# Asking for a token stream on two DMA queues: even pieces by SyncE, odd pieces by ScalarE

## The chip, the cores and the metric

One Trainium2 chip runs the kernel on 8 cores. Each core has five engines with programs of their own: TensorE (PE in the rows), VectorE (DVE), ScalarE (ACT), GpSimd (POOL) and SyncE (SP). Sixteen DMA engines per core move the data; an engine asks for a transfer with one instruction on its own queue. Each core works on 8 of the 64 batch rows with all the weights, and no core talks to another. The time is the device time of the slowest core, in microseconds (us); smaller is better.

## The reference

A tower of four layers works on `x` of shape (64, 5000). The first step is the tokenizer: 16 experts share one input and one mask, and give 16 tokens of width 128 per batch row.

```
def _L0_tok_ref(x, weight, bias, mask):      # weight (16, 5000, 128), mask (5000, 128)
    W = weight * mask[None, :, :]
    out = jnp.einsum('bg,egp->bep', x, W)
    return out + bias[None, :, :]

h = _L0_tok_ref(x, L0_tok_weight, L0_tok_bias, L0_tok_mask)
h = h + _L0_attn_ref(_layernorm(h, axis=-1), ...)
h = h + _L0_ffn_ref(_layernorm(h, axis=-1), ...)
...                                           # layers L1 to L3: attention and experts each
```

The attention of layer 0 has per token two parts: softmax(Q_f * K_f) * V_f, and a softmax over the 128 x 128 products of Q_t and K_t of one token, applied to V_t. The later layers are left alone by the change. All numbers are f32.

## The kernel before, in words

**The pieces.** The first 4992 of the 5000 input columns are cut into 39 chunks of 128, and the 16 experts into 4 groups of 4. A piece is 3 chunks of one group, 128 partitions x 1536 numbers, 768 KB; only the last 3 chunks of the last group are pieces of one chunk (256 KB). That gives 54 pieces, 39,936 KB, numbered 0 to 53 (list `pieces`, L215 and L216); groups begin at pieces 0, 13, 26 and 39. A piece lies in one of 8 slots of the tile `big`, slot = number modulo 8. The masks (`tok_m`, 2,496 KB) are in SBUF once, in three parts of 3, 9 and 27 chunks (L219): 192, 576 and 1,728 KB.

**Who does what.** SyncE (`tok_sp`, L231) asks for the input columns, the masks and all pieces in the order in which they are used. From piece 8 on it first waits for `tok_used`, that is, until TensorE is done with the piece that was in the slot. After piece 6 it asks for the pack of the first weights. Behind the last piece it asks without a wait for `natf`, two packs of weights and six experts, for what follows. VectorE (`tok_dve`, L256) multiplies each piece by its mask in place (L266) when it has landed, and tells `tok_masked`. TensorE (`tok_pe`, L283) then multiplies the spread input columns by it, 4 matmuls per chunk, and tells `tok_used`. ScalarE only spreads the input columns (L279) in this stage, and then works for the attention.

**What hides in the stream.** When a group of experts is summed, its attention is worked out while the next group's pieces come: after given pieces TensorE (`a0_hidden_pe`, L453), VectorE and ScalarE (`a0_act`, L507) do its steps. ScalarE's order for a group is: the layernorm's root and `gathr`; copies (L514 to L518); `kst` and `v` (L520, L523); eight masked copies (L528); four exponentials (L539); one copy (L544). The last group's attention has no stream to hide in, and stands between the last piece and the first layernorm of the rest.

**Matmuls that only keep TensorE busy.** `keep_warm(n, to)` (L340) multiplies the identity n times into a bank that nobody reads. From piece 12 on it follows each piece, with n of 2 or 3, but in the last group only its first 8 pieces (39 to 46). Three and four more stand in the last group's attention (`a0_pe`, L480).

**Order.** All of it is written out by hand: each engine executes its program in order, and a wait holds back everything that is behind it on that engine. A DMA that an engine asks for stands in the same program.

## Time and profile before

| | us |
|---|---|
| median of three runs | 354.38 |
| the three runs | 354.38, 341.55, 355.67 |
| the profiled execution | 340.91 |
| its span on the slowest core (core 6) | 339.0 |
| spans of the 8 cores | 334.9 to 339.0 |
| stream of pieces in core 6 (first ask to the last group's sum) | 2.1 to 143.8 |

The profiled execution's own time is 1.9 us above its span. The page says, per engine, how long it was busy and what ended its idle time; the chain of waits goes back from the last instruction to what released each step. A row of a timeline gives the start, the length (of a merged row: from the first to the last end), the engine, the line and how many instructions were merged; in brackets stands the idle time before it and who ended it. The granted clock of TensorE is 1.00 at 2.4 GHz and 0.50 at 1.2 GHz. A matmul in f32 shows as two records.

### The profile page before, as it was taken

Reading aid. Unit: us, or ns where it says so; the run is one execution under the profiler, and the core shown is the slowest. Engines: PE = TensorE matmul, PEld = TensorE weight load, DVE = VectorE, ACT = ScalarE, POOL = GpSimd, SP = SyncE. Lnnn points to the kernel's source line nnn. Section 1 sums busy time; section 2 is a strip of 40 time slices with the busy share of each in tenths; the row PEclk is TensorE's granted clock in tenths of the full one; section 3 lists DMA queues with packets and bytes.
Section 4 is the critical chain, followed back from the end, with each engine's and each line's share of the span. In section 5 each row is a group of like instructions: output and inputs, shape, how many; then the busy total and the mean of one; then the engine's idle time right before and its main releaser. Section 6 shows DMA issues by size and latency. Waiting matters only on the chain.

```text
span 339.0 us, 8020 instructions; the slowest of 8 cores (334.9 to 339.0 us)
## 1 busy us (share of the span) xinstructions
PE 292.6 (86%) x3293; PEld 238.1 (70%) x3293; DVE 214.3 (63%) x459; ACT 143.2 (42%) x417; POOL 29.5 (9%) x56
## 2 busy tenths in 40 slices
PE   0326489998999799799999999999999999999997
PEld 0214358666757565565998799658898976889996
DVE  0446787978977896662566776596388868346122
ACT  2000001620440153025674634691568747547663
POOL 2000000000000000000761013072000000000000
PEclk9999999999999999769999999999999999999999
DMA  7999999999999999999473028990006750005870
GB/s 199 316 339 338 336 332 346 326 342 326 334 322 346 330 341 321 325 326 346 136 207 120 3 82 279 317 362 29 2 0 188 247 189 0 4 2 140 290 256 8
DMA packets 16167, 76.72 MB, mean 226 GB/s; under 512 B 1793, under 2 KB 2433, under 8 KB 15490
## 3 DMA queue, kind: packets, MB, share of 16 engines
q1 hardware_dynamic: 16130, 76.20, 68.9%
q8 instruction: 26, 0.43, 0.5%
q14 instruction: 11, 0.09, 0.1%
HBM read 76.13 MB, written 0.07 MB: 225 GB/s over the span
## 4 chain that ended last, share of the span: by engine, by line
PE 57%; DMA 24%; DVE 12%; ACT 3%; issue 2%; SPq 1%; DVEq 0%; ACTq 0%
PE banks L182 56%; DMA big<-tok_w 24%; DVE big L266 4%; DVE big L1464 1%; SPq L229 1%; ACT big L539 1%; PE banks L351 1%; DVE big L1446 0%; DVE stat L314 0%; ACT big L1867 0%; DVE xT L334 0%; ACT big L803 0%; DVE xN L329 0%; DVE y L1468 0%; ACT weights L539 0%
## 5 line engine op out<-in xcount | busy, mean ns | idle before, releaser
L266 DVE TENSOR_TENSOR big<-big,weights 128x1536 f32<-128x1536 f32 (+1 forms) x54 | 91.0, 1698 | 40.8 <-DMA big<-tok_w 39.9
L182 PE MATMUL banks<-weights 128*128 128x128 f32 (+4 forms) x632 | 87.9, 344 | 0.4 <-ACT weights L539 0.4
L182 PE MATMUL banks<-big,side 128*32 128x128 f32 x1248 | 55.2, 321 | 35.9 <-DVE big L266 35.8
L182 PEld LDWEIGHTS banks<-weights 128*128 128x128 f32 (+2 forms) x632 | 64.4, 180 | 23.7 <-issue 22.1
L182 PEld LDWEIGHTS banks<-big,side 128*32 128x32 f32 x1248 | 37.6, 127 | 48.3 <-DVE big L266 31.3
L310 ACT ACTIVATE stat<-stat,eps 128x1 f32<-128x1 f32 x11 | 3.2, 295 | 87.6 <-DVE stat L315 87.6
L182 PE MATMUL banks<-wslot,hid 128*128 128x128 f32 x280 | 36.9, 276 | 0.5 <-DVE zN L835 0.5
L182 PEld LDWEIGHTS banks<-wslot,hid 128*128 128x128 f32 x280 | 33.9, 192 | 0.9 <-ACT big L807 0.6
L182 PE MATMUL banks<-xT,wslot 128*128 128x128 f32 x240 | 31.4, 277 | 0.1
L182 PEld LDWEIGHTS banks<-xT,wslot 128*128 128x128 f32 x240 | 28.9, 192 | 0.5 <-DVE hid L821 0.3
L803 ACT ACTIVATE hid<-banks,weights 128x128 f32<-128x128 f32 x72 | 20.3, 370 | 8.1 <-PE banks L182 8.1
L835 DVE SCALAR_TENSOR_TENSOR hN<-banks,gate,hN 128x128 f32<-128x128 f32 x27 | 9.5, 351 | 22.3 <-PE banks L182 22.0
L539 ACT ACTIVATE weights<-banks 128x1024 f32<-128x1024 f32 x14 | 13.9, 1024 | 17.5 <-PE banks L182 17.5
L182 PE MATMUL banks<-big 64*64 64x64 f32 (+4 forms) x278 | 18.5, 257 | 1.0 <-DVE big L1458 0.4
L182 PEld LDWEIGHTS banks<-big 64*64 64x64 f32 (+2 forms) x278 | 12.8, 138 | 5.6 <-issue 2.6
L928 POOL TENSOR_TENSOR big<-weights,xN 128x1024 f32<-128x1024 f32 x1 | 2.4, 2356 | 158.1 <-DVE xN L329 158.1
L182 PE MATMUL banks<-big,weights 128*128 128x128 f32 (+5 forms) x100 | 13.0, 300 | 0.4 <-ACT big L539 0.2
L803 ACT ACTIVATE big<-banks,weights 128x128 f32<-128x128 f32 x40 | 11.3, 364 | 3.2 <-PE banks L182 3.2
L182 PEld LDWEIGHTS banks<-big,weights 128*128 128x128 f32 (+5 forms) x100 | 10.4, 169 | 3.1 <-issue 1.7
L826 DVE SCALAR_TENSOR_TENSOR hid<-banks,nb,big 128x128 f32<-128x128 f32 x40 | 11.3, 344 | 1.3 <-ACT big L807 1.0
L182 PE MATMUL banks<-weights,big 64*64 64x64 f32 (+6 forms) x104 | 11.2, 267 | 0.8 <-ACT big L1857 0.4
L796 ACT ACTIVATE hid<-banks,weights 128x128 f32<-128x128 f32 x32 | 9.0, 379 | 3.8 <-PE banks L182 3.8
(383 smaller groups left out, 354.3 us busy)
## 6 DMA issues: line engine op xcount, KB each, us to landing
big<-tok_w SPq DMA_DIRECT2D x51, 768.0 KB, 15.8
wslot<-ffn SPq DMA_DIRECT2D x31, 512.0 KB, 5.3
wslot<-ffn SPq DMA_DIRECT2D x8, 384.0 KB, 4.1
side<-ffn SPq DMA_DIRECT2D x5, 512.0 KB, 5.4
weights<-pack SPq DMA_DIRECT2D x1, 2387.5 KB, 17.0
weights<-pack SPq DMA_DIRECT2D x1, 2387.0 KB, 22.0
weights<-pack SPq DMA_DIRECT2D x1, 2052.5 KB, 21.4
weights<-tok_m SPq DMA_DIRECT2D x1, 1728.0 KB, 15.5
```

The source lines that it names most:

```text
L182: return nc.tensor.matmul(o, l, r, start=start, stop=stop, skip_group_check=True, **kw)
L229: sp.dma_start(dst, src).then_inc(S[name], 16)
L266: o.tell(V.tensor_tensor(w, w, m.unsqueeze(2).to_broadcast([128, n, ET, D]), ALU.mult), "tok_masked")
L310: o.step(A.activation(dst, var, ACT.Ln, bias=eps[:, 0:1]))
L351: o.tell(nc.tensor.transpose(bank(7, 0, 128), xN[:, :], W("ident")), "ln_turned")
L539: o.tell(A.activation(ex_of(g, cc), PS[:, b0 * 512:(b0 + 2) * 512], ACT.Exp), "a0_exp")
L796: last = A.activation(hid_slot(x)[:, f * 128:(f + 1) * 128], up(x, f), ACT.Relu, bias=W("f0_b1", 4 * e + f, 4 * e + f + 1))
L803: last = A.activation(dst[:, f * 128:(f + 1) * 128], up(x, f), func, bias=W(name, 4 * e + f, 4 * e + f + 1), scale=-1.0 if k == 2 else 1.0)
L826: last = V.scalar_tensor_tensor(out=hid_slot(x)[:, at], in0=up(x, f), scalar=nb2[:, 4 * e + f:4 * e + f + 1], in1=exp_slot(x)[:, at], op0= ...
L835: o.tell_step(V.scalar_tensor_tensor(out=sink, in0=result(x), scalar=g[:, e:e + 1], in1=sink, op0=ALU.mult, op1=ALU.add), "ffn_sum")
L928: o.tell(Q.tensor_tensor(xb[:, :, :], W("f0_b2").rearrange("p (e d) -> p e d", d=D), xN[:, :].unsqueeze(1).to_broadcast([128, 8, D]), ALU. ...
L1464: o.tell(V.tensor_tensor_scan(quarter(dA[c], q), quarter(dA[c], q), bank(4 + q), 0.0, ALU.mult, ALU.add), "a2_scan")
```

## The change

SyncE asks for the input columns and the even pieces, ScalarE for the first two parts of the masks and the odd pieces. SyncE asks for the third mask part ahead of piece 2, as the second thing behind piece 0. ScalarE asks for pieces 1, 3, 5 and 7 before its table load, and for the others at fixed places of `a0_act`, each behind a wait for its slot. The last two pieces of 3 chunks are six of one chunk, so there are 56 pieces, 39,936 KB as before; the bytes in HBM are laid out to match. SyncE now waits until 48 pieces are used before it asks for `natf` and the packs. TensorE does `keep_warm` also after pieces 47 to 53: two each up to 49, and one each after.

```diff
--- before.py
+++ after.py
@@ -213,7 +213,7 @@
         base = sb("base", [128, D])
         masks = WP[3][:, 0:GC * D]
         pieces = [(g, c, CHUNKS) for g in range(GROUPS) for c in range(0, GC, CHUNKS)]
-        pieces[-1:] = [(GROUPS - 1, c, 1) for c in range(GC - CHUNKS, GC)]
+        pieces[-2:] = [(GROUPS - 1, c, 1) for c in range(GC - 2 * CHUNKS, GC)]
         PIECES = len(pieces)
         first_piece = [min(u for u, p in enumerate(pieces) if p[0] == g) for g in range(GROUPS)] + [PIECES]
         mask_parts = [(0, 3), (3, 12), (12, GC)]
@@ -228,22 +228,33 @@
         def load(sp, dst, src, name):
             sp.dma_start(dst, src).then_inc(S[name], 16)
 
+        def mask_load(eng, k):
+            m0, m1 = mask_parts[k]
+            load(eng, masks[:, m0 * D:m1 * D], a["tok_m"][:, m0 * D:m1 * D], f"mask_loaded{k}")
+
+        def piece_load(eng, u):
+            g, c0, n = pieces[u]
+            if u >= TSLOTS:
+                eng.wait_ge(*done("tok_used", u - TSLOTS + 1))
+            at = 128 * ET * D * (g * GC + c0)
+            load(eng, big(u % TSLOTS * SLOT, n * ET * D), a["tok_w"][at:at + 128 * n * ET * D].rearrange("(p c) -> p c", p=128),
+                 f"tok_loaded{u % TSLOTS}")
+
+        def odd_loads(act, begin, end):
+            for u in range(begin | 1, min(end, PIECES), 2):
+                piece_load(act, u)
+
         def tok_sp(sp):
             load(sp, xcols[:, :], a["tok_x"], "tokx_loaded")
-            for u, (g, c0, n) in enumerate(pieces):
-                s = u % TSLOTS
-                for k, (m0, m1) in enumerate(mask_parts):
-                    if g == 0 and c0 == max(m0 - 2 * CHUNKS, 0):
-                        load(sp, masks[:, m0 * D:m1 * D], a["tok_m"][:, m0 * D:m1 * D], f"mask_loaded{k}")
-                if u >= TSLOTS:
-                    sp.wait_ge(*done("tok_used", u - TSLOTS + 1))
-                at = 128 * ET * D * (g * GC + c0)
-                load(sp, big(s * SLOT, n * ET * D), a["tok_w"][at:at + 128 * n * ET * D].rearrange("(p c) -> p c", p=128),
-                     f"tok_loaded{s}")
+            for u in range(0, PIECES, 2):
+                if u == 2:
+                    mask_load(sp, 2)
+                piece_load(sp, u)
                 if u == 6:
                     load(sp, xrem[:, :], a["tok_xrem"], "pack0")
                     load(sp, natb[:, :], a["a0_natb"], "pack0")
                     load(sp, WP[0][:, :], a["pack0"], "pack0")
+            sp.wait_ge(*done("tok_used", PIECES - 8))
             load(sp, natf[:, :], a["a0_natf"], "natf")
             load(sp, WP[1][:, :], a["pack1"], "pack1")
             load(sp, WP[2][:, :], a["pack2"], "pack2")
@@ -303,6 +314,8 @@
                     pe.wait_ge(*done("pack0", 48))
                 if u >= 12 and u - first_piece[g] < (8 if g == GROUPS - 1 else CHUNKS * GC):
                     keep_warm(3 if u - first_piece[g] < 4 else 2, bank(0 if u - first_piece[g] < 2 else tok_bank(g + 1), 0, 128))
+                elif u >= 12 and u < PIECES - 2:
+                    keep_warm(2 if n > 1 else 1, bank(0, 0, 128))
 
 
         def rstd_act(o, var, eps, dst, name):
@@ -507,9 +520,12 @@
         def a0_act(act, o):
             act.wait_ge(*done("a0_v1ones"))
             for g in range(GROUPS):
+                now = first_piece[g + 1]
+                odd_loads(act, first_piece[g] + 14 if g else 8, now + 6)
                 act.wait_ge(*done("a0_var", g + 1))
                 rstd_act(o, stat[:, 7:8], eps5[:, :], stat[:, 8:9], "a0_rstd")
                 o.tell(A.activation(gathr, W("gath"), ACT.Copy, scale=stat[:, 8:9]), "a0_gathr")
+                odd_loads(act, now + 6, now + 8)
                 act.wait_ge(*done("a0_xt", g + 1))
                 o.tell(A.activation(xt_of(g).rearrange("p (e s b) -> p e s b", e=ET, s=4),
                                     bank(6, 128, 160).rearrange("p (e b) -> p e b", e=ET).unsqueeze(2).to_broadcast([128, ET, 4, BC]),
@@ -522,6 +538,7 @@
                 for h in range(2):
                     o.tell(A.activation(v1_groups[:, 2 * h:2 * h + 2, :, 0].rearrange("p x (e k) -> p x e k", e=2),
                                         v[:, :, h, :].rearrange("p (x e) k -> p x e k", x=2), ACT.Identity, bias=W("a0_vtb")), "a0_v")
+                odd_loads(act, now + 8, now + 10)
                 if g < GROUPS - 1:
                     act.wait_ge(*done("a0_qm", g + 1))
                     for b in range(BC):
@@ -532,6 +549,7 @@
                     act.wait_ge(*done("a0_qm", g + 1))
                     o.tell(A.activation(qmask[:, 3 * D:4 * D], qm, ACT.Copy, scale=W("a0_hot", 3, 4)), "a0_mask_last")
                 for cc in range(4):
+                    odd_loads(act, now + 10 + cc, now + 11 + cc)
                     act.wait_ge(*done("a0_arg", 4 * g + cc + 1))
                     if 4 * g + cc >= 2 and (g < GROUPS - 1 or cc < 2):
                         act.wait_ge(*done("a0_pv", 4 * g + cc - 1))
@@ -2096,6 +2114,10 @@
         @block.scalar
         def _(act):
             o = Teller(act, S["act_step"], S)
+            mask_load(act, 0)
+            odd_loads(act, 0, 2)
+            mask_load(act, 1)
+            odd_loads(act, 2, 8)
             log_exp_tables()
             act.wait_ge(*done("eps", 5))
 
@@ -2263,7 +2285,7 @@
         np.concatenate([w["L3_ffn_re_w1"], w["L3_ffn_se_w1"]]), down(np.concatenate([w["L3_ffn_re_w2"], w["L3_ffn_se_w2"]]))], axis=2)
     tw = w["L0_tok_weight"][:, :rem].reshape(GROUPS, ET, 128, GC, D).transpose(0, 2, 3, 1, 4)
     steps = [(g, c, CHUNKS) for g in range(GROUPS) for c in range(0, GC, CHUNKS)]
-    steps[-1:] = [(GROUPS - 1, c, 1) for c in range(GC - CHUNKS, GC)]
+    steps[-2:] = [(GROUPS - 1, c, 1) for c in range(GC - 2 * CHUNKS, GC)]
     shared["tok_w"] = np.concatenate([tw[g, :, c:c + n].reshape(-1) for g, c, n in steps])
     shared["tok_m"] = w["L0_tok_mask"][:rem].reshape(128, GC * D)
     shared["a0_natf"] = np.concatenate([w[f"L0_attn_W_{n}"].T for n in nat[2:]], axis=1)
```

SyncE's program from its start, before; `big` are the slots, the second number of a size is the columns per partition (1536: a piece of 3 chunks, 512: of one), `weights` the masks and the packs.

```order
L229 DMA xcols<-tok_x 128x312
L229 DMA weights<-tok_m 128x384
L229 DMA weights<-tok_m 128x1152
L229 DMA big<-tok_w 128x1536 x2
L229 DMA weights<-tok_m 128x3456
L229 DMA big<-tok_w 128x1536 x5
L229 DMA xrem<-tok_xrem 128x128
L229 DMA natb<-a_natb 1x640
L229 DMA weights<-pack 128x1197
L229 DMA big<-tok_w 128x1536
L229 DMA big<-tok_w 128x1536 [waits s_tok_used] x43
L229 DMA big<-tok_w 128x512 [waits s_tok_used] x3
```

And SyncE's program after the change:

```order
L229 DMA xcols<-tok_x 128x312
L229 DMA big<-tok_w 128x1536
L229 DMA weights<-tok_m 128x3456
L229 DMA big<-tok_w 128x1536 x3
L229 DMA xrem<-tok_xrem 128x128
L229 DMA natb<-a_natb 1x640
L229 DMA weights<-pack 128x1197
L229 DMA big<-tok_w 128x1536 [waits s_tok_used] x21
L229 DMA big<-tok_w 128x512 [waits s_tok_used] x3
L229 DMA natf<-a_natf 128x384 [waits s_tok_used]
```

The 28 even pieces stay here with the largest mask part and the first pack; `natf` has a wait of its own.

ScalarE's program after the change, where the attention of group 0 hides in group 1's pieces (L527 `gathr`, L530 to L539 the copies and `v`, L545 the masked copies, L557 the exponentials, L562 the last copy):

```order
L527 ACTIVATE gathr<-weights,stat 128x32 [waits s_a0_rstd]
L229 DMA big<-tok_w 128x1536 [waits s_tok_used]
L530 ACTIVATE weights<-banks 128x128 [waits s_a0_xt]
L533 ACTIVATE xT<-banks 128x32
L534 ACTIVATE weights<-banks 128x128
L536 ACTIVATE weights<-banks,weights 128x128 [waits s_a0_kv]
L539 ACTIVATE weights<-banks,weights 128x2x8 x2
L229 DMA big<-tok_w 128x1536 [waits s_tok_used]
L545 ACTIVATE weights<-weights 128x128 [waits s_a0_qm]
L545 ACTIVATE weights<-weights 128x128 x7
L229 DMA big<-tok_w 128x1536 [waits s_tok_used]
L557 ACTIVATE weights<-banks 128x1024 [waits s_a0_arg] x2
```

The three asks are those for pieces 19, 21 and 23; before there was none on this engine, and the other rows stood in the same order.

TensorE's program at the end of the stream, the difference (`big,side` are a piece's matmuls, `weights` 128x128 the keep-warm ones, `natb,ones` a step of the hidden attention):

```order
-L182 MATMUL banks<-big,side 32x128 x36
+L182 MATMUL banks<-weights 128x128 x2
+L182 MATMUL banks<-big,side 32x128 x12
+L182 MATMUL banks<-weights 128x128 x2
+L182 MATMUL banks<-big,side 32x128 x4
+L182 MATMUL banks<-weights 128x128
+L182 MATMUL banks<-big,side 32x128 x4
+L182 MATMUL banks<-weights 128x128
+L182 MATMUL banks<-big,side 32x128 x4
+L182 MATMUL banks<-weights 128x128
+L182 MATMUL banks<-big,side 32x128 x4
```

Keep-warm matmuls stand between the pieces where nothing stood before, and pieces of 4 matmuls follow where one of 12 was.

## Rows read from the trace of the kernel before

**Rows 1.** Cores: span and mean granted clock.

```profile
core 1: 334.9 us, clock 0.995
...
core 3: 338.1 us, clock 0.990
...
core 6: 339.0 us, clock 0.985
```

**Rows 2.** Page: chain by line; costliest group, with idle time and its releaser.

```profile
PE banks L182 56%; DMA big<-tok_w 24%; DVE big L266 4%; DVE big L1464 1%; SPq L229 1%; ACT big L539 1%; PE banks L351 1%; DVE big L1446 0%; DVE stat L314 0%; ACT big L1867 0%; DVE xT L334 0%; ACT big L803 0%; DVE xN L329 0%; DVE y L1468 0%; ACT weights L539 0%
...
L266 DVE TENSOR_TENSOR big<-big,weights 128x1536 f32<-128x1536 f32 (+1 forms) x54 | 91.0, 1698 | 40.8 <-DMA big<-tok_w 39.9
```

**Rows 3.** Stretches of core 6: engines' busy time, granted clock, DMA share, GB/s.

```profile
10.00:130.00 120.00, 95.77 (x1440) 66.96 (x1444) 91.54 (x80) 25.39 (x64) 0.00 (x0) 1.00 1.00 334
...
220.00:226.00 6.00, 6.00 (x15) 2.66 (x14) 5.47 (x7) 6.00 (x21) 3.82 (x4) 1.00 0.97 328
226.00:228.00 2.00, 2.00 (x16) 1.66 (x15) 2.00 (x3) 2.00 (x8) 1.92 (x3) 1.00 0.94 402
```

**Rows 4.** The same of core 1.

```profile
226.00:228.00 2.00, 1.92 (x16) 1.73 (x16) 1.93 (x3) 0.00 (x0) 1.17 (x1) 1.00 0.00 0
```

**Rows 5.** Page: DMA issues, KB each, median us from issue to landing.

```profile
big<-tok_w SPq DMA_DIRECT2D x51, 768.0 KB, 15.8
...
weights<-tok_m SPq DMA_DIRECT2D x1, 192.0 KB, 2.7
```

**Rows 6.** Timeline of SyncE's issues, core 6.

```profile
0.74 0.38 SPq L229 DMA_DIRECT2D xcols<-tok_x  x1
1.18 0.90 SPq L229 DMA_DIRECT2D weights<-tok_m  x2
...
130.85 0.52 SPq L229 DMA_DIRECT2D natf<-a_natf  x1
131.41 1.35 SPq L229 DMA_DIRECT2D weights<-pack  x2
```

**Rows 7.** Stretches of core 6's opening: length, granted clock, DMA share, GB/s.

```profile
2.00:4.00 2.00, 1.00 1.18 242
4.00:6.00 2.00, 1.00 0.78 229
6.00:8.00 2.00, 1.00 0.99 290
8.00:10.00 2.00, 1.00 1.01 341
```

**Rows 8.** Timeline of VectorE at the stream's end and after, core 6.

```profile
139.12 3.56 DVE L266 TENSOR_TENSOR big<-big,weights 128x1536 f32<-128x1536 f32 x4 [0.81 <-DMA big<-tok_w]
143.79 0.30 DVE L314 BATCH_NORM_STATS2 stat<-banks 128x6 f32<-128x128 f32 x1 [1.10 <-PE banks L182]
...
159.49 0.30 DVE L314 BATCH_NORM_STATS2 stat<-banks 128x6 f32<-128x128 f32 x1 [0.65 <-PE banks L182]
```

**Rows 9.** The same, core 1.

```profile
141.67 0.30 DVE L314 BATCH_NORM_STATS2 stat<-banks 128x6 f32<-128x128 f32 x1 [0.55 <-PE banks L182]
155.31 0.30 DVE L314 BATCH_NORM_STATS2 stat<-banks 128x6 f32<-128x128 f32 x1 [0.65 <-PE banks L182]
```

**Rows 10.** The same, core 3.

```profile
143.25 0.30 DVE L314 BATCH_NORM_STATS2 stat<-banks 128x6 f32<-128x128 f32 x1 [0.55 <-PE banks L182]
158.45 0.30 DVE L314 BATCH_NORM_STATS2 stat<-banks 128x6 f32<-128x128 f32 x1 [0.65 <-PE banks L182]
```

**Rows 11.** TensorE in stretches of core 6: busy time, granted clock, DMA share, GB/s.

```profile
139.00:144.00 5.00, 3.30 (x59) 0.57 0.99 304
144.00:150.00 6.00, 5.93 (x21) 0.51 0.97 322
```

**Rows 12.** Stretch of core 3, columns as in rows 3.

```profile
146.00:150.00 4.00, 4.00 (x18) 2.54 (x17) 3.56 (x10) 1.20 (x4) 0.00 (x0) 0.57 1.01 327
```

**Rows 13.** Timeline of core 6: piece 13 on TensorE, then ScalarE's `v` of group 0.

```profile
51.67 1.51 PE L182 MATMUL banks<-big,side 128*32 128x128 f32 x24
...
59.55 0.44 ACT L523 ACTIVATE weights<-banks,weights 128x16 f32<-128x16 f32 x2
```

**Rows 14.** Timeline of core 6: keep-warm matmuls behind a piece.

```profile
122.61 0.94 PE L182 MATMUL banks<-weights 128*128 128x128 f32 x6
```

**Rows 15.** TensorE's waits, core 6, 82 to 113 us: total, times, longest.

```profile
PE banks L182 <- DVE big L266: 2.7, 3, 1.0
```

## The prediction

> **What bounds the kernel now.** I read the cores first: the slowest is core 6 at 339.0 us, core 3 has 338.1 and core 1 334.9 [rows 1]. Then the chain of waits and the costliest groups: 24% of the chain is the transfer of pieces, and VectorE sat idle 39.9 us until a piece landed [rows 2]. Then the stretches: from 10 to 130 us core 6's DMA engines are busy all the time (share 1.00) and bring 334 GB/s, while TensorE is busy 95.77 of 120 us, the rest of it spread over waits [rows 3]. So the stream is bound by bytes: 39,936 KB of pieces, 2,496 KB of masks and 821 KB of columns and first pack are 44.3 MB, and at 334 GB/s they take 132.6 us.
>
> Can a second queue bring them faster? From 226 to 228 us core 6, still on SyncE's one queue, moves 402 GB/s [rows 3]; core 1 moves nothing then [rows 4]. From 220 to 226, while others load too, core 6 has 328. One queue can thus feed the engines 20% faster than they run in the stream; what holds them at 334 is shared with other cores, and a second queue doesn't widen that.
>
> Last I read the stream's end on three cores, from the statistics of the last group's sum (first L314) to those of the next layernorm (second L314). Core 1 needs 155.31 - 141.67 = 13.64 us [rows 9], core 6 159.49 - 143.79 = 15.70 [rows 8], core 3 158.45 - 143.25 = 15.20 [rows 10]. Core 6 has TensorE at 0.57 and 0.51 there [rows 11], and core 3 at 0.57 from 146 to 150 [rows 12]: half clock, 1.2 GHz, after TensorE had waited for the last pieces (busy 3.30 of 5 us in rows 11). From the second L314 to the end all three need the same: 339.0 - 159.49 = 179.5, 334.9 - 155.31 = 179.6, 338.1 - 158.45 = 179.7. A gain or loss up to the second L314 thus arrives at the end whole.
>
> **The change, part by part.**
>
> *Keep-warm between the last pieces.* Ten calls are added behind pieces 47 to 53, each 0.31 us (six records, three calls, take 0.94 [rows 14]): 3.1 us of work on TensorE, which waits there. If it keeps the full clock, core 6 saves 15.70 - 13.64 = 2.06 us, and the wait for TensorE ahead of its first L314 falls from 1.10 to the 0.55 of core 1 [rows 8, 9]: 2.6 us together, 336.4. Core 3 saves 1.56 and has 336.5, which is then the slowest. I take -2.5. A call can hold back a real matmul that stands behind it by at most its 0.31 us; the calls before the last two pieces are over when those have been multiplied, so I take 0. If the half clock stays, the term is 0 and it is a rival below.
>
> *Six single chunks at the end.* Before, VectorE works through the last four pieces without a break in 3.56 us [rows 8], longer than the last three take to land (786 KB at 334 GB/s: 2.35 us) plus one small multiply (3.56 less 1.7 for the large one [rows 2] leaves 0.6 each): 2.95. With singles the last multiply starts when its piece lands: -0.6, or 0 where the pieces come late.
>
> *The opening.* From 2 to 8 us core 6's engines move 242, 229 and 290 GB/s where 8 to 10 has 341 [rows 7]; against 334 this lacks 184 + 210 + 88 = 482 KB, 1.4 us. With requests from two engines the ramp may be steeper: 0 to -1.4. SyncE asks every 0.44 us [rows 6] for transfers that last 0.48, 0.59 and 1.76 us at 334, so asking is hardly what lacks; I take -0.5. The Trainium skill (DMA: Bandwidth & Descriptors, "Issuing engines are not separate DMA queues") says that DMAs from different engines run on the same 16 engines and that issuing from several saves only the sequencer's time. By it this term is 0 and the sum 0.5 us higher, 339.0.
>
> *Order in the opening.* The 1,728 KB of masks now stand ahead of piece 2 on SyncE's queue alone. Before, piece 2 had 5.07 MB through its end on one queue, 15.2 us; now 3.50 MB at half the rate, 21.0. So VectorE gets the early even pieces some 5 us later, while odd ones lie ready. No bytes are lost: the odd queue fills its four slots, then SyncE's has the engines alone. What lags is TensorE, which I put at 4.5 us when group 1 begins. In group 1 it has no wait to catch up in; in group 2 it waits 2.7 us [rows 15], and in the last group for pieces again. 0 to +1.8 (4.5 - 2.7); I take 0, since what ends the stream is the last bytes.
>
> *Asks by ScalarE.* 28 pieces and two mask parts. An ask held SyncE some 0.45 us in the opening [rows 6]; on ScalarE most stand in front of waits that are longer anyway, and each wait for a slot names a piece that TensorE has passed before it can release ScalarE's next step. So ScalarE's compute isn't held back: 0. But it asks late. Piece 21's slot is free when TensorE is done with piece 13, at 51.67 + 1.51 = 53.18; ScalarE gets there after `v` at 59.55 + 0.44 = 59.99 [rows 13]: 6.8 us late, the worst place. The cover: a piece takes 15.8 us from ask to landing, a small mask part 2.7 [rows 5]. At half rate a piece needs 4.7 us itself, so 15.8 - 2.7 - 4.7 = 8.4 us are spent in the queue, and a lateness of 6.8 is hidden. Cost 0; without the cover, the rival below.
>
> *What now passes the last pieces.* Before, `natf` and the packs stood behind the last piece on the same queue [rows 6]. Now SyncE asks for them once 48 pieces are used, while 53 and 55 may still be coming on ScalarE's queue. If both queues get equal shares and ScalarE's is behind by d, with d from 0 to one piece at half rate (4.7 us), the last piece is late by d/2: 0 to +2.4. No row has two queues, so I take the middle, +1.2. The loads that are passed aren't missed: the chain has no transfer between 145 us and the layernorm.
>
> Sum on the span: 339.0 - 2.5 - 0.6 - 0.5 + 0 + 0 + 1.2 = 336.6. The profiled execution took 340.91, 1.9 us over its span, so 338.5, 0.7% less. The runs shown are 341.55, 354.38 and 355.67: the profile stands with the lowest, 13.5 us under the median, and nothing in it explains the other two. The forecast is on the scale of 341. Its own range is 335 (passing loads free, opening -1.4) to 342 (all bounds on the bad side, +2.4 and +1.8).
>
> **The rivals.**
>
> *The half clock stays.* In core 3 the clock falls only at 146 us, behind the gap between the first L314 and the next matmuls, which the change leaves as it is [rows 12]; for it stands also that the last two pieces get no call. Against it: core 1 keeps the full clock with the same gap. If it hits the latest core, +1.6: 340. Chance 0.17.
>
> *Two queues move more.* Each engine would have two streams of requests to choose from; nothing in the trace has two, and against it stands the 402 GB/s of one. A quarter of the way from 334 to 402 is 351 GB/s: 132.6 us become 126.2, and the time 332. The Trainium skill (HBM Reference, "Specifications (TRN2)") puts a core's share, with both cores of a pair loading, at 358 GB/s; the stream's 334 is 7% under it. By that figure the stream would shorten by 8.9 us to 329.6, an estimate from the page. Chance 0.16.
>
> *ScalarE asks too late (slower).* Its place is the asks for pieces 19 to 25 and the like in groups 1 to 3, three times. If the queue ahead of such a piece is shorter than its 6.8 us of lateness, because the order of the opening has put TensorE behind and slots come free later, VectorE waits for an odd piece while the even slots are full, and the DMA engines run dry. With a cover c the price is 3 x (6.8 - c): from c below 3.7 it is over 9 us, and c = 3 gives 11.4 us, 350. For it: 8.4 less the 4.5 us of lag is 3.9. Against it: while the odd queue is empty the even one has all the engines, so bytes are lost only once four even pieces (9.4 us at 334) have landed too. Chance 0.20, of which 0.13 above 347.7.
>
> **How the numbers follow.** Forecast 0.47, half clock 0.17, more throughput 0.16, late asks 0.20. I predict 338.5 us. 2% of 340.91, about what a measurement of this kernel can tell from no change, sets the borders 334.1 and 347.7. Faster: 0.13 of the throughput case and 0.04 of the forecast's lower end, 0.17. Slower: 0.13 and 0.01 of the rest, 0.14. Within: 0.69. The range goes from 331 to 353: below, it takes in the throughput case, above, the late asks at 350, and a median drawn from the upper two of the runs shown (354.4 - 2.4 = 352).
>
> **What would show it.** Right: between 20 and 130 us a DMA share of 1.00 and 330 to 340 GB/s over both queues; the first L314 of the last group at 141 to 143.5 on all cores and 13.64 us to the next one, with the clock at 1.00 from 139 to 150. Passing loads: `natf` landing before the last single piece. The opening: piece 2 multiplied near 25 us instead of near 20. Wrong: a rate above 345 (second rival); slices of the stream with a DMA share under 0.9 and waits of VectorE for odd pieces (third); a first L314 later than 145; a difference behind the second L314, where 179.6 us should stand.

## The result, and the profile after

The change made the kernel slower: the ratio of after to before is 1.0199, 95% interval 1.0113 to 1.0285; whether it is more than 2% the interval leaves open. The profiled execution took 347.37 us, against 340.91 before. (In some executions the cores of one die, or of both, are some per cent slower, whatever the kernel; ratios here leave these executions out, and where a profile has such cores I read the others.)

First the cores, each with its span and mean granted clock. The slowest is now core 7, 6.5 us above the 339.0 of [rows 1]; all eight lie within 3.1 us, from 342.4 up.

```profile
core 7: 345.5 us, clock 0.990
```

Then the page: the chain of waits by line, and the costliest group with its idle time and releaser. TensorE's matmuls (L182) went from 56% of the chain to 66%, the transfer of pieces from 24% to 15% [rows 2]. VectorE's idle time until a piece landed fell from 39.9 to 32.3 us, yet the kernel is slower: less idle time on one engine is no gain if another engine is the next bound.

```profile
PE banks L182 66%; DMA big<-tok_w 15%; DVE big L277 4%; DVE big L1482 1%; DVE stat L327 1%; ACT big L557 1%; PE banks L364 0%; DVE big L1464 0%; ACT big L1885 0%; SPq L229 0%; ACT stat L323 0%; DVE xT L347 0%; DVE xN L342 0%; ACT big L821 0%; DVE y L1486 0%
...
L277 DVE TENSOR_TENSOR big<-big,weights 128x1536 f32<-128x1536 f32 (+1 forms) x56 | 89.1, 1639 | 39.5 <-DMA big<-tok_w 32.3
```

The timeline of core 7's VectorE has the statistics of the four groups (57.01, 87.40, 120.73, 152.34) and of the next layernorm (165.97; in [rows 8] the last two were 143.79 and 159.49). In the brackets: the wait ahead of the instruction and who ended it. Below it core 6 of the kernel before, its first three groups.

```profile
57.01 0.30 DVE L327 BATCH_NORM_STATS2 stat<-banks 128x6 f32<-128x128 f32 x1 [0.21 <-PE banks L182]
...
87.40 0.30 DVE L327 BATCH_NORM_STATS2 stat<-banks 128x6 f32<-128x128 f32 x1 [1.58 <-PE banks L182]
...
120.73 0.30 DVE L327 BATCH_NORM_STATS2 stat<-banks 128x6 f32<-128x128 f32 x1 [1.58 <-PE banks L182]
...
152.34 0.30 DVE L327 BATCH_NORM_STATS2 stat<-banks 128x6 f32<-128x128 f32 x1 [3.51 <-PE banks L182]
...
165.97 0.30 DVE L327 BATCH_NORM_STATS2 stat<-banks 128x6 f32<-128x128 f32 x1 [0.65 <-PE banks L182]
```

```profile
50.62 0.30 DVE L314 BATCH_NORM_STATS2 stat<-banks 128x6 f32<-128x128 f32 x1
...
82.15 0.29 DVE L314 BATCH_NORM_STATS2 stat<-banks 128x6 f32<-128x128 f32 x1
...
112.87 0.29 DVE L314 BATCH_NORM_STATS2 stat<-banks 128x6 f32<-128x128 f32 x1
```

So the stream of the slowest core ends 152.34 - 143.79 = 8.55 us later, the stretch behind it is 15.70 - 13.63 = 2.07 us shorter, and from the layernorm on nothing changed: 345.5 - 165.97 = 179.5, as in all cores before. 8.55 - 2.07 = 6.48, the whole difference. The wait for TensorE ahead of the last group's statistics grew from 1.10 to 3.51 us: VectorE is done, TensorE is not.

Group by group, the slowest core is behind by 6.39 us when group 1 begins, by 5.25 at its end, by 7.86 after group 2 and by 8.55 at the last statistics. In the medians over the eight cores the lag is 6.0, 4.3, 4.4 and 7.7 us. Group 1 thus makes up a part, and the last group adds to the lag on the typical core.

Core 7's stretches, one per group, show why (columns as in [rows 3]: length, busy time of TensorE, of its weight loads, VectorE, ScalarE, GpSimd, then granted clock, DMA share, GB/s). Below it core 6 of the kernel before, over the same three groups.

```profile
57.00:87.00 30.00, 29.94 (x440) 21.45 (x444) 25.29 (x24) 8.98 (x22) 0.00 (x0) 1.00 0.93 287
87.00:121.00 34.00, 31.86 (x461) 23.00 (x452) 25.65 (x25) 8.87 (x22) 0.00 (x0) 0.90 0.99 322
121.00:152.00 31.00, 30.42 (x453) 20.80 (x452) 23.17 (x25) 8.98 (x22) 0.00 (x0) 1.00 0.86 279
```

```profile
51.00:82.00 31.00, 30.41 (x448) 21.45 (x447) 25.27 (x23) 8.98 (x22) 0.00 (x0) 1.00 1.01 337
82.00:113.00 31.00, 28.29 (x444) 19.91 (x444) 26.21 (x26) 8.98 (x22) 0.00 (x0) 1.00 1.00 331
113.00:144.00 31.00, 27.91 (x431) 19.45 (x432) 23.67 (x24) 8.97 (x22) 0.00 (x0) 0.93 1.00 331
```

Before, the DMA engines were full in all three groups (share 1.00 or 1.01), and TensorE was busy for 30.41, 28.29 and 27.91 of 31 us beside them. After, TensorE is full in the first and the last of them and the DMA engines are not: shares of 0.93 and 0.86. With so little slack TensorE makes up a small part of a late start. Group 2 is another matter: there TensorE waited 2.13 us for piece 27, and behind the wait its clock fell, to 0.56 from 95 to 100 us. That group took 33.33 us on this core, where the median over the cores is 31.6.

```profile
91.77 0.86 PE L182 MATMUL banks<-big,side 128*32 128x128 f32 x24 [2.13 <-DVE big L277]
```

```profile
95.00:100.00 5.00, 5.00 (x42) 4.06 (x42) 3.19 (x6) 0.81 (x5) 0.00 (x0) 0.56 1.00 322
```

To compare kernels I use four numbers, medians over the cores: **T0**, when group 0's statistics begin (and group 1 on TensorE); **g3**, the time from group 2's statistics to group 3's; **T1**, when the last group's statistics begin; and how many cores need over 14 us from T1 to the next layernorm, where 13.64 is the full clock ("half-clock cores"; a fall of the clock inside the stream isn't counted). The slowest core's span stands beside them.

```
kernel                                      T0     g3     T1     half-clock cores   span
before                                      50.8   29.0   142.3  2                  339.0
after                                       56.8   31.6   149.9  0                  345.5
e1  after without the ten calls             56.8   29.9   148.1  5                  350.9
e2  after, masks over both queues           55.3   31.9   148.4  0                  343.4
e3  e1 and e2                               55.3   29.7   145.3  5                  341.9
e4  one queue, singles, ten calls           50.6   32.4   144.9  0                  340.8
e5  before, three calls                     51.1   30.1   143.0  0                  340.8
e6  before, singles alone                   50.8   28.3   140.9  4                  336.5
e7  two queues in the opening alone         51.1   34.3   147.0  0                  (343.0)
e8  two queues behind the opening alone     55.3   31.6   148.5  0                  (343.9)
e9  after, big mask part in three           55.5   33.1   150.0  0                  346.1
e10 after, one call per piece 12 to 46      56.8   30.5   147.8  0                  346.5
e11 after, five odd asks later              54.9   32.4   149.0  0                  347.2
e12 one queue, singles, two calls           50.9   28.6   141.6  0                  336.7
e13 e8, e11's delay, two calls              55.4   29.5   146.2  3                  350.1
e14 after with two calls for the ten        56.8   29.6   147.7  4                  349.6
e15 e8, asks less delayed, two calls        53.5   29.6   145.9  2                  344.0
```

e7 and e8 are read on cores 2 to 7, and the spans in brackets are the longest of those.

### The profile page after: what moved, and what is told of

Same layout as the page of the kernel before. It is cut to its first block, busy times and chain, and to the rows that moved or that the text cites. A ratio compares the mean times of both kernels' runs of the same rounds, so it can differ in the third digit from the quotient of the medians.

```text
span 345.5 us, 8064 instructions; the slowest of 8 cores (342.4 to 345.5 us)
## 1 busy us (share of the span) xinstructions
PE 295.5 (86%) x3313; PEld 240.4 (70%) x3313; DVE 212.4 (61%) x461; ACT 143.0 (41%) x417; POOL 29.5 (9%) x56
## 4 chain that ended last, share of the span: by engine, by line
PE 67%; DMA 15%; DVE 11%; ACT 3%; issue 2%; SPq 0%; DVEq 0%; ACTq 0%
PE banks L182 66%; DMA big<-tok_w 15%; DVE big L277 4%; DVE big L1482 1%; DVE stat L327 1%; ACT big L557 1%; PE banks L364 0%; DVE big L1464 0%; ACT big L1885 0%; SPq L229 0%; ACT stat L323 0%; DVE xT L347 0%; DVE xN L342 0%; ACT big L821 0%; DVE y L1486 0%
## 5 line engine op out<-in xcount | busy, mean ns | idle before, releaser
L277 DVE TENSOR_TENSOR big<-big,weights 128x1536 f32<-128x1536 f32 (+1 forms) x56 | 89.1, 1639 | 39.5 <-DMA big<-tok_w 32.3
L182 PE MATMUL banks<-weights 128*128 128x128 f32 (+5 forms) x652 | 92.1, 343 | 0.4 <-ACT weights L557 0.4
L182 PE MATMUL banks<-big,side 128*32 128x128 f32 x1248 | 55.5, 320 | 38.8 <-DVE big L277 38.6
L182 PEld LDWEIGHTS banks<-weights 128*128 128x128 f32 (+2 forms) x652 | 67.2, 180 | 24.9 <-issue 22.6
L182 PEld LDWEIGHTS banks<-big,side 128*32 128x32 f32 x1248 | 37.0, 126 | 50.6 <-DVE big L277 32.1
L182 PE MATMUL banks<-wslot,hid 128*128 128x128 f32 x280 | 36.9, 276 | 0.5 <-DVE zN L853 0.5
L182 PEld LDWEIGHTS banks<-wslot,hid 128*128 128x128 f32 x280 | 33.9, 192 | 0.9 <-ACT big L825 0.6
L182 PE MATMUL banks<-xT,wslot 128*128 128x128 f32 x240 | 31.4, 277 | 0.1
L182 PEld LDWEIGHTS banks<-xT,wslot 128*128 128x128 f32 x240 | 28.9, 192 | 0.5 <-DVE hid L839 0.3
L557 ACT ACTIVATE weights<-banks 128x1024 f32<-128x1024 f32 x14 | 13.9, 1024 | 16.6 <-PE banks L182 16.6
L182 PE MATMUL banks<-big 64*64 64x64 f32 (+4 forms) x278 | 18.5, 257 | 1.0 <-DVE big L1476 0.4
L182 PEld LDWEIGHTS banks<-big 64*64 64x64 f32 (+2 forms) x278 | 12.8, 138 | 5.6 <-issue 2.6
L182 PE MATMUL banks<-big,weights 128*128 128x128 f32 (+5 forms) x100 | 13.0, 300 | 0.4 <-ACT big L557 0.2
L182 PEld LDWEIGHTS banks<-big,weights 128*128 128x128 f32 (+5 forms) x100 | 10.4, 169 | 3.0 <-issue 1.7
L182 PE MATMUL banks<-weights,big 64*64 64x64 f32 (+6 forms) x104 | 11.1, 267 | 0.8 <-ACT big L1875 0.4
## 6 DMA issues: line engine op xcount, KB each, us to landing
big<-tok_w ACTq DMA_DIRECT2D x25, 768.0 KB, 10.1
weights<-pack SPq DMA_DIRECT2D x1, 2387.5 KB, 16.7
```

Source lines behind the costliest of these rows:

```text
L182: return nc.tensor.matmul(o, l, r, start=start, stop=stop, skip_group_check=True, **kw)
L277: o.tell(V.tensor_tensor(w, w, m.unsqueeze(2).to_broadcast([128, n, ET, D]), ALU.mult), "tok_masked")
L557: o.tell(A.activation(ex_of(g, cc), PS[:, b0 * 512:(b0 + 2) * 512], ACT.Exp), "a0_exp")
```

## The experiments

My theory after the result: the lag comes from the order in the opening (masks ahead of piece 2 on one queue), and the ten calls hold TensorE back at the end. The rivals: ScalarE asks too late; the two queues as such.

**The ten calls taken out (e1).**

```
-                elif u >= 12 and u < PIECES - 2:
-                    keep_warm(2 if n > 1 else 1, bank(0, 0, 128))
```

> The change without the ten keep-warm calls behind pieces 47 to 53. Theory 'TensorE is full': in the changed kernel TensorE works without a break from about 92 us to the last sum, so each call that stands between the last pieces lengthens the path: three periods of a large piece by 0.64 us and four of a small one by 0.35, 3.3 us. The last group's statistics should come at about 149 instead of 149.2 to 152.3 (slowest core), the span be about 342 and the time about 1.01 of before; the clock may fall in the tail on a core or two, which gives up to 2 us back. Theory 'late asks' (ScalarE asks for odd pieces too late and the DMA engines run dry): the calls wait for pieces anyway, no change, 1.02 of before.

The runs took 347.86 to 354.01 us, so more than after (346.83 and 347.37), though g3 fell from 31.6 to 29.9. Five cores fall to the half clock behind T1. Core 0, from its last group's statistics to the layernorm's, needs 169.87 - 153.19 = 16.7 us; the line of stretches has its clock at 0.65 in between:

```profile
153.19 0.30 DVE L325 BATCH_NORM_STATS2 stat<-banks 128x6 f32<-128x128 f32 x1 [0.78 <-PE banks L182]
...
169.87 0.30 DVE L325 BATCH_NORM_STATS2 stat<-banks 128x6 f32<-128x128 f32 x1 [0.65 <-PE banks L182]
```

```profile
153.00:165.00 12.00, 11.58 (x50) 7.49 (x46) 5.57 (x17) 4.57 (x13) 0.00 (x0) 0.65 0.99 325
```

Core 1 begins group 1 at 56.07 and has T1 at 142.60, as early as before: without the calls, and with the clock held, the lag of 6 us can be made up. With the calls no core did that. The calls both cost and give.

**The opening put back in order (e2), and both (e3).** The masks go out in four parts, the small ones and the last on ScalarE's queue.

```
-        mask_parts = [(0, 3), (3, 12), (12, GC)]
+        mask_parts = [(0, 3), (3, 12), (12, 27), (27, GC)]
...
-            odd_loads(act, 0, 2)
             mask_load(act, 1)
+            odd_loads(act, 0, 2)
+            mask_load(act, 3)
             odd_loads(act, 2, 8)
```

> The change with the opening put in the order of use on both queues: the largest mask part is cut in two (15 and 12 chunks), one half ahead of piece 2 on SyncE's queue, the other ahead of piece 3 on ScalarE's, and the second mask part stands ahead of piece 1 instead of behind it. Theory 'TensorE is full': group 1 begins (first group's statistics) at 51 to 53 us instead of 55.9 to 58.3; TensorE's pace of 30.3, 31.6 and 31.6 us per group then ends the stream at 145 to 147, span 338 to 340, 0.99 to 1.005 of before. Theory 'late asks': ScalarE's later asks are as late as before, so the last statistics stay at 149 or later and the time at 1.015 or more.

> Both: the opening in order of use and no keep-warm calls in the tail; ScalarE still asks for all odd pieces. Theory 'TensorE is full': the stream is bound by bytes again, last statistics at 141.5 to 144, span 335 to 339 depending on the clock, 0.985 to 1.0 of before. Theory 'late asks': 149 or later, 1.015 or more.

e2 gave 1.0235 (1.0149 to 1.0322), and T0 came down by 1.5 of 6 us only. e3 ran at 343.79 to 351.57. Mask order is a quarter of the lag at most; the theory's first half falls.

**One queue with the end of the change (e4), and its parts (e5, e6, e12).** e4 is the kernel before with the six singles and the ten calls, e6 with the singles alone, e5 with one call behind each of pieces 47, 48 and 49 and no singles, e12 with the singles and one call behind 48 and 49.

```
-        pieces[-1:] = [(GROUPS - 1, c, 1) for c in range(GC - CHUNKS, GC)]
+        pieces[-2:] = [(GROUPS - 1, c, 1) for c in range(GC - 2 * CHUNKS, GC)]      (e4, e6, e12)
+                elif u >= 12 and u < PIECES - 2:
+                    keep_warm(2 if n > 1 else 1, bank(0, 0, 128))                   (e4)
+                elif 47 <= u <= 49:
+                    keep_warm(1, bank(0, 0, 128))                                   (e5; e12: 48 <= u <= 49)
```

> The kernel before, all asks by SyncE in the old order, with the six single chunks and the ten keep-warm calls alone. Theory 'TensorE is full': group 1 begins at 50.4 to 52 as before, the calls cost up to 3.3 us where TensorE is late and save up to 2.6 where the clock fell: last statistics at 142 to 145.5, 0.99 to 1.005 of before. Theory 'late asks': nothing is late here, so this is the gain that was forecast for the tail: 0.99.

> The kernel before with nothing but one keep-warm call behind each of pieces 47, 48 and 49 (0.9 us of TensorE in all, where it waits for the last pieces). Theory 'TensorE is full': the last statistics move by less than 0.6 us (141.7 to 144), and the half clock in the tail, 1.6 to 2.1 us on the slowest core, is rarer: 0.99 to 1.0 of before. Under 'late asks' nothing differs from that; the run looks for a version that beats both.

> The kernel before with the last two large pieces as six of one chunk, and nothing else. Theory 'TensorE is full': the last group's calls are what cost in the one-queue kernel, so without them the last group takes 28 to 30 us again instead of 31.6, and the last statistics come at 141 to 143.5; 0.99 to 1.0 of before. If the single chunks themselves cost (three more asks, more waits), the last group takes 30.5 or more and the statistics come at 144 or later.

> The single chunks on one queue with one keep-warm call behind each of pieces 48 and 49, 0.6 us of TensorE in all. Looks for a version at or under the kernel before: 'TensorE is full' gives 141.3 to 144 for the last statistics and 0.985 to 1.0, depending on how many cores keep the full clock behind them. If even two calls cost their whole length on every core, the last statistics come 0.6 us later than without them.

e4: 1.0096 (1.0041 to 1.015), slower by about 1%; T1 144.9 where e6 has 140.9. The ten calls, on one queue, cost 4.0 us at T1 with nothing else changed. Core 1 of e4 waits for TensorE 3.70 us ahead of its last statistics (upper row); core 2 of e6 waits 0.66:

```profile
144.65 0.30 DVE L316 BATCH_NORM_STATS2 stat<-banks 128x6 f32<-128x128 f32 x1 [3.70 <-PE banks L182]
```

```profile
140.42 0.30 DVE L314 BATCH_NORM_STATS2 stat<-banks 128x6 f32<-128x128 f32 x1 [0.66 <-PE banks L182]
```

In the changed kernel the calls stand between the last pieces' matmuls without a gap (TensorE of core 7; the rows that read `banks<-weights` are the calls, two behind a large piece and one behind a single, repeated):

```profile
147.10 0.86 PE L182 MATMUL banks<-big,side 128*32 128x128 f32 x24
147.89 0.71 PE L182 MATMUL banks<-weights 128*128 128x128 f32 x4
148.53 0.42 PE L182 MATMUL banks<-big,side 128*32 128x128 f32 x8
148.89 0.49 PE L182 MATMUL banks<-weights 128*128 128x128 f32 x2
149.30 0.43 PE L182 MATMUL banks<-big,side 128*32 128x128 f32 x8
```

Without calls, in core 2 of e6, the last nine chunks run as one row:

```profile
138.18 2.17 PE L182 MATMUL banks<-big,side 128*32 128x128 f32 x72
140.28 0.94 PE L182 MATMUL banks<-weights 128*128 128x128 f32 x6
```

There a chunk takes (140.28 - 138.18) / 9 = 0.23 us, so a large piece 0.70. With calls a large piece's start is 148.53 - 147.10 = 1.43 us ahead of the next one's, a single's 149.30 - 148.53 = 0.77: 0.73 more for a pair of calls, 0.54 more for one alone. 3 x 0.73 + 4 x 0.54 = 4.4 us, more than the 3.1 that ten calls last, so the switches between calls and pieces take time too. That is g3: five cores of the changed kernel have it at 31.60 or 31.61 us, though their groups start at different times, and 31.6 - 4.4 = 27.2 is e6's shortest (27.17, core 2); its median is 28.3. (The other three cores of the changed kernel have 33.0 to 33.2 us, at a mean granted clock of 0.95 in the group.) A duration that is equal on many cores speaks for one engine's own work, not for a wait for landings.

The calls do hold the clock: no half-clock core in e4, where e6 has four. But two calls hold it too: in e12 all eight cores need 13.63 or 13.64 us behind T1, and T1 is only 0.7 later than in e6. e12 ran at 338.55 and 339.5 us beside 338.71 and 339.94 of the kernel before, e6's profiled execution at 338.39; their slowest spans are 336.7 and 336.5 against 339.0. That is 0.7% in the spans of one profile each, and nothing that the times show. Three calls without the singles (e5) held the clock on all eight cores too, with T1 at 143.0 and on one core at 147.45; its profiled execution took 342.65.

**The two queues taken apart (e7, e8).** e7 uses ScalarE's queue for the opening only, through piece 7; e8 loads the opening by SyncE as before and sends odd pieces to ScalarE's queue from piece 9 on. Both keep the singles and the ten calls.

```
-            for u in range(begin | 1, min(end, PIECES), 2):                          (e7, in odd_loads)
+            for u in range(begin | 1, min(end, 8), 2):                               (e7)
...
-            for u in range(0, PIECES, 2):
+            for u in [0, 2, 4, 6] + list(range(8, PIECES)):                          (e7)
+            for u in list(range(8)) + list(range(8, PIECES, 2)):                     (e8)
...
-            mask_load(act, 0)                                                        (e8; parts 0 and 1 to SyncE)
-            odd_loads(act, 0, 2)                                                     (e8)
-            mask_load(act, 1)                                                        (e8)
-            odd_loads(act, 2, 8)                                                     (e8)
```

> The changed kernel with both queues in the opening alone: ScalarE asks for the first two mask parts and pieces 1, 3, 5 and 7, SyncE for everything else, all pieces from 8 on. Single chunks and the ten tail calls stay, so it compares with the one-queue kernel with these two (last statistics 143.9 to 147.5). Theory 'TensorE is full': most of the loss is here; group 1 begins at 54 to 57 us, the last statistics come at 148 to 151, 1.015 to 1.02 of before. Theory 'late asks': no late asks are left, so 144 to 147 and 1.01.

> The opposite: the opening through piece 8 on SyncE's queue in the old order, ScalarE asks for the odd pieces from 9 on as in the change. Theory 'TensorE is full': pieces come in pairs, so group 1 begins 1 to 2.5 us later than with one queue (51.5 to 54), and the last statistics come at 145 to 149, 1.01 to 1.015 of before. Theory 'late asks': the full loss of the change, 149 to 152, 1.02.

This settled where the lag arises, against what I had expected. With two queues in the opening T0 is 51.1, no lag; with the opening as before and two queues behind it T0 is 55.3. (e7's last statistics come at 147.0, 2.1 behind e4's, but its last group begins where e4's does, at 112.9 and 112.8. On three of its six cores that group ran at a granted clock of 0.86 and took 35.5 us, on two at 1.00 and 31.6, as in e4.) Core 3 of e7 waits 0.41 us for a piece at 37.60; core 2 of e8 waits 6.62 us until 42.12. (The rows of line 277 and 279 are VectorE's multiplies of pieces.)

```profile
37.60 1.76 DVE L277 TENSOR_TENSOR big<-big,weights 128x1536 f32<-128x1536 f32 x1 [0.41 <-DMA big<-tok_w]
...
50.90 0.29 DVE L327 BATCH_NORM_STATS2 stat<-banks 128x6 f32<-128x128 f32 x1
```

```profile
42.12 1.76 DVE L279 TENSOR_TENSOR big<-big,weights 128x1536 f32<-128x1536 f32 x1 [6.62 <-DMA big<-tok_w]
...
55.13 0.29 DVE L329 BATCH_NORM_STATS2 stat<-banks 128x6 f32<-128x128 f32 x1
```

In the changed kernel core 0 has the same wait, 8.83 us:

```profile
18.48 1.76 DVE L277 TENSOR_TENSOR big<-big,weights 128x1536 f32<-128x1536 f32 x1 [6.24 <-DMA weights<-tok_m]
22.85 3.43 DVE L277 TENSOR_TENSOR big<-big,weights 128x1536 f32<-128x1536 f32 x2 [2.62 <-DMA big<-tok_w]
...
44.84 3.43 DVE L277 TENSOR_TENSOR big<-big,weights 128x1536 f32<-128x1536 f32 x2 [8.83 <-DMA big<-tok_w]
```

Counted through VectorE's multiplies, what it waits for is piece 8, multiplied at 44.84 where this core had it at 37.39 before; in e8 it is piece 7. Both come over SyncE's queue. ScalarE has nothing to do in the opening, so its asks for 9, 11 and the next go out the moment a slot comes free. On core 7 SyncE asks for piece 8 at 13.93 us, and ScalarE for 9 at 22.64 and for 11 at 28.16; the last number of the lower two rows is the time from the ask to the landing, of piece 8 and of piece 9.

```profile
13.93 43.40 SPq L229 DMA_DIRECT2D big<-tok_w  x7
22.64 26.82 ACTq L229 DMA_DIRECT2D big<-tok_w  x5
...
big<-tok_w SPq DMA_DIRECT2D x1, 768.0 KB, 30.1
big<-tok_w ACTq DMA_DIRECT2D x1, 768.0 KB, 12.7
```

So piece 9 landed at 35.3 us and piece 8, asked for 8.7 us before it, at 44.0; piece 11 landed at 40.7. On all eight cores 9 and 11 land ahead of 8. ScalarE's queue is short, while SyncE's still holds the even pieces up to 8 and the first pack. A new theory: odd pieces are asked for too early and overtake even ones that are wanted first. All bytes come (336 GB/s with a share of 1.00 from 10 to 57 us on core 7) but in the wrong order, and VectorE, which takes pieces in turn, waits. The rival, that ScalarE asks too late, would be helped by asking earlier and hurt by asking later.

**Later asks (e11, e13, e15).** e11 has ScalarE ask for pieces 9 to 17 only when three more pieces have been used. e13 does so with e8's opening and two calls at the end; e15 asks a little earlier than e13, with which its expectation compares.

```
-                eng.wait_ge(*done("tok_used", u - TSLOTS + 1))
+                eng.wait_ge(*done("tok_used", u - 4 if u in (9, 11, 13, 15, 17) else u - TSLOTS + 1))     (e11, e13)
+                eng.wait_ge(*done("tok_used", {9: 5, 11: 6, 13: 7, 15: 9, 17: 11}.get(u, u - TSLOTS + 1)))   (e15)
```

> The changed kernel with one number different: ScalarE asks for pieces 9, 11, 13, 15 and 17 only when TensorE is done with three more pieces than the slot needs. It asks later, on purpose. Theory 'overtaking' (odd pieces that are asked for as soon as a slot is free land up to four pieces ahead of their turn and take the bytes from the even pieces that are due): group 1 begins at 51 to 54 us instead of 55.9 to 58.3, the last statistics come 2 to 4 us earlier than the change's 149.2 to 152.3. Theory 'late asks': later asks make it worse, group 1 begins at 57 or later. Theory 'opening order' (the largest mask part ahead of piece 2 is what puts TensorE behind): no change, 56 to 58.

> Odd pieces from 9 on by ScalarE, opening through piece 8 on SyncE's queue in the old order, pieces 9 to 17 held back as in the gated run, and two keep-warm calls (behind pieces 48 and 49) instead of ten. Theory 'overtaking plus calls': with no piece ahead of its turn group 1 begins at 50.5 to 53, TensorE's bare pace carries it to 141.5 to 145, span 335 to 338.5 at full clock, 0.99 to 1.005 of before. If two queues cost something in any order, group 1 begins at 54 or later and the last statistics come after 146.

> As the run with the old opening, the gate and two calls, but the gate is milder: pieces 9, 11, 13, 15 and 17 are asked for when 5, 6, 7, 9 and 11 pieces are used (before: 5, 7, 9, 11 and 13; in the change 2, 4, 6, 8 and 10). Theory 'order alone': with asks neither far ahead nor late, group 1 begins at 51 to 53.5 us and VectorE waits less than 2 us for any piece between 40 and 55 us. Theory 'two queues cost in any order': 54 or later again.

Asking later made group 1 begin earlier: T0 54.9 in e11 for after's 56.8, and 53.5 in e15 for e8's 55.3. So "asks too late" is out as the cause of the lag at T0, and "too early" gains its second witness. (The whole kernel gained nothing clear: e11 took 345.73 and 349.12 us.) But e13 is no better than e8, 55.4. There the delay was too long: core 3 waits 3.13 us for piece 8 until 40.10 and again 2.93 until 53.30, where piece 13 comes late. In e15 core 5 still waits 3.29 us for piece 8, until 41.46.

```profile
40.10 3.43 DVE L279 TENSOR_TENSOR big<-big,weights 128x1536 f32<-128x1536 f32 x2 [3.13 <-DMA big<-tok_w]
...
53.30 1.76 DVE L279 TENSOR_TENSOR big<-big,weights 128x1536 f32<-128x1536 f32 x1 [2.93 <-DMA big<-tok_w]
```

```profile
41.46 3.43 DVE L279 TENSOR_TENSOR big<-big,weights 128x1536 f32<-128x1536 f32 x2 [3.29 <-DMA big<-tok_w]
```

e13 came to 1.0362 (1.0274 to 1.045); e15 to 1.0163 (0.989 to 1.0435), which doesn't tell it from before. The 2.7 us that e15 still lags is near the time of one piece (786 KB at 334 GB/s: 2.35 us), and one piece still overtakes there: on core 5 ScalarE asks for piece 9 at 28.85 and it lands 10.1 us later, at 39.0, ahead of piece 8 at 41.4. On all eight cores 9 is ahead of 8, by 0.9 to 2.4 us. No run with two queues behind the opening lands all pieces in their order, so whether they would then cost anything stays open.

**The two costs at once (e14, e10).** e14 is the changed kernel with e12's two calls for the ten. e10 leaves the ten and puts one call behind pieces 12 to 46 in place of two or three, to see whether TensorE, with slack, catches up.

```
-                    keep_warm(2 if n > 1 else 1, bank(0, 0, 128))                    (e14: only for 48 <= u <= 49, one call)
-                    keep_warm(3 if u - first_piece[g] < 4 else 2, ...
+                    keep_warm(1, ...                                                 (e10)
```

> The change with two keep-warm calls (behind pieces 48 and 49) instead of ten, nothing else. 'Overtaking plus calls': group 1 begins at 56 to 58 as in the change; the last group takes 28.5 to 29.5 us instead of 31.6 on cores whose clock holds, so the last statistics come at 144 to 149; some cores fall to half clock, since TensorE now meets gaps. If the calls were not on the path, 149 to 152 as in the change.

> The changed kernel with one keep-warm call behind each piece from 12 to 46 instead of three or two; both queues, the opening and the tail's ten calls as in the change. It gives TensorE back 0.31 us per call left out, 5.3 us in each of groups 1 and 2 and 3.7 in the last. Theory 'TensorE is full': group 1 still begins at 56 to 58 us, but TensorE catches up, the pieces set the pace again and the last statistics come at 142 to 145 instead of 149.2 to 152.3; span 336 to 339, 0.985 to 1.0 of before, if the clock holds. Theory 'late asks': the last statistics stay at 148 or later, since ScalarE's asks are where they were.

With e12, e4 and after, e14 makes a square of T1: one queue 141.6 with two calls and 144.9 with ten; two queues 147.7 and 149.9. The second queue costs 6.1 and 5.0 us, the eight more calls 3.3 and 2.2. Yet e14 is no faster than after: its ratio to before is 1.0306 (1.0227 to 1.0385), where after has 1.0199, and its span is 349.6 us. Four cores fall to the half clock behind T1, and its slowest core's T1 is 153.98. On one queue two calls were enough, on two they weren't, in the one profile of each.

e10 is mixed. Core 2, whose clock held, did group 1 in 82.78 - 56.22 = 26.6 us, where core 6 of the changed kernel, whose clock held there too, took 85.73 - 57.01 = 28.7: seventeen calls fewer gave 2.2 us. But other cores lost the clock (core 5: 0.71 from 57 to 89 us), and the profiled execution took 348.73. It can't say what the lag alone is worth.

```profile
57.00:89.00 32.00, 32.00 (x406) 21.14 (x410) 25.17 (x24) 8.84 (x22) 0.00 (x0) 0.71 0.87 272
```

**Shorter rows on SyncE's queue (e9).** The big mask part is asked for in three loads of nine chunks, so that its rows (4,608 B in place of 13,824) are shorter than a piece's (6,144).

```
-        mask_parts = [(0, 3), (3, 12), (12, GC)]
+        mask_parts = [(0, 3), (3, 12), (12, 21), (21, 30), (30, GC)]
```

> The changed kernel with the largest mask part asked for as three loads of 9 chunks at the same place of the same queue: rows of 4,608 B per partition instead of 13,824 B. If each DMA engine takes the two queues in turn by rows, a queue with long rows gets more bytes per turn: the 576 KB mask part on ScalarE's queue then lands earlier, and piece 1 is multiplied at 13.5 to 15.5 us instead of 18.5 to 19.2. If the shares don't depend on the rows, it stays at 18 to 19.5. The total time stays that of the change under both (0 rounds, one look).

Core 0 multiplies piece 1 at 14.64 instead of 18.48 us, and waits for pieces 2 and 3 until 28.16 instead of 22.85:

```profile
14.64 1.76 DVE L278 TENSOR_TENSOR big<-big,weights 128x1536 f32<-128x1536 f32 x1 [2.29 <-DMA weights<-tok_m]
28.16 3.43 DVE L278 TENSOR_TENSOR big<-big,weights 128x1536 f32<-128x1536 f32 x2 [11.76 <-DMA big<-tok_w]
```

T0 is 55.5, the profiled execution 347.98 us: the shares of the queues moved, the lag hardly.

## Why the prediction was wrong, point by point

Two terms of the sum that were taken as 0 failed: what the ten calls hold back, and what the order of the pieces costs. Behind both stands one reading.

*What bounds the kernel* was right on the bytes, and misleading on TensorE. "TensorE is busy 95.77 of 120 us, the rest of it spread over waits" [rows 3] is an average over an opening with half a load and the groups behind it:

```profile
10.00:51.00 41.00, 21.45 (x318) 14.45 (x319) 25.45 (x18) 0.00 (x0) 0.00 (x0) 1.00 1.00 331
51.00:130.00 79.00, 74.32 (x1124) 52.51 (x1127) 66.09 (x63) 25.39 (x64) 0.00 (x0) 1.00 1.00 335
```

Of the 24.23 us in which TensorE was idle, 19.55 lay ahead of 51 us, where neither the lag nor the calls fall, and 4.68 behind. A group has some slack, but little. Core 6 of the changed kernel did group 1 in 28.72 us at the full clock, and three of e8's six cores agree with it to 0.01 us, which speaks for TensorE's own work; before, the group took 31.5. The prediction gave group 1 nothing to catch up in and group 2 2.7 us [rows 15]; the medians show 1.8 us made up in group 1 and none in group 2, in which core 7 even lost 2.6.

*Keep-warm between the last pieces* was half right. The gain came: 13.63 or 13.64 us behind T1 on all cores, 2.07 on the core of the profile. Its cost, taken as 0 because TensorE "waits there", is 4.4 us by the rows and 3.3 (e12 to e4, eight calls) to 4.0 us (e6 to e4, ten) at T1. Before the change TensorE waited 1.7 of the last 5 us [rows 11], on one core; the prediction set 3.1 us of work against that without the subtraction.

*Order in the opening* missed most. The sum took 0, with a bound of +1.8 from a lag of 4.5 us less 2.7 of catching up. The lag is 6.0 us at group 1 and still 4.4 when the last group begins, and it arises not where I put it, at the masks, but behind the opening, when ScalarE's idle queue runs ahead (e7, e8). That odd pieces "lie ready" while even ones come late was the right picture; that this would end when the odd queue's slots are full was wrong, since each used odd slot is asked for again at once. The 4.4 us, the 3.3 to 4.0 of the calls and the -1.4 of the singles (below) make 6.3 to 7.0 of the 7.7 us at T1; the rest is not assigned.

*Asks by ScalarE* were priced at 0. At the place that the prediction called the worst, piece 21, that held: core 7 asked 6.5 us late, and the piece landed before VectorE came to it. At piece 27 it did not hold, on the slowest core. Its slot was free when TensorE had done piece 19, at 74.93 + 0.86 = 75.79 us; ScalarE asked for it at 79.79, behind the last copy of the hidden attention (79.78), 4.0 us late. VectorE waited 1.65 us until it landed, and TensorE 2.13, the wait behind which the clock fell in group 2.

```profile
74.93 0.86 PE L182 MATMUL banks<-big,side 128*32 128x128 f32 x24
...
79.79 5.08 ACTq L229 DMA_DIRECT2D big<-tok_w  x3
...
89.95 3.43 DVE L277 TENSOR_TENSOR big<-big,weights 128x1536 f32<-128x1536 f32 x2 [1.65 <-DMA big<-tok_w]
```

On the other cores TensorE waited 0.5 to 1.4 us at this piece. No run changes this ask alone (the later asks of e11, e13 and e15 are those for pieces 9 to 17), so its price is read from rows and not shown by an experiment. The slower rival, late asks, had the right sign and gave 350, near the result, but not the main mechanism: the lag shrank when ScalarE asked later (e11, e15).

*Six single chunks* were put at -0.6 and gave -1.4 at T1 on one queue (e6, 142.3 to 140.9). *The opening* was put at -0.5 and gave nothing: e7's T0 is 51.1, before's 50.8. The rule of the Trainium skill (DMA: Bandwidth & Descriptors, "Issuing engines are not separate DMA queues"), by which issuing from several engines saves only the sequencer's time, agrees with this; the order of landing did change.

*What passes the last pieces* was put at +1.2 and isn't seen. Core 7 asks for `natf` at 143.28 us, but the tail is then TensorE's: VectorE had 3.51 us to spare at T1.

*The rivals.* Half clock: it did not stay, with ten calls; with none or two on two queues it did, on some cores. Two queues move more: no, 336 GB/s from 10 to 57 us on core 7, where one queue had 334 [rows 3]. The Trainium skill's 358 GB/s share (HBM Reference, "Specifications (TRN2)") was not reached in the stream with either.

The prediction's own signs pointed to the error: "a first L314 later than 145" and "slices of the stream with a DMA share under 0.9 and waits of VectorE for odd pieces" both came true. (One bound was also added up wrongly: with the passing loads free and the opening at -1.4 the sum gives 338.5 - 1.2 - 0.9 = 336.4, not 335.)

## What to carry to other kernels

Before you call an engine free, cut the stretch where the loop reaches its steady state: an average that takes in the start-up hides how little slack the engine has there, and filler work or a lag put on it then arrives for the most part. Two queues into one ring of buffers need a common order: a queue whose issuer is idle asks as soon as it may, and what it brings early delays what the other brings. Price filler by the row of the engine at that very place, on the slowest core, and try the smallest dose: here, on one queue, two calls of 0.3 us held the clock as ten did, at a fraction of the cost.
